# One written-out plan for the sixteen units of a linear-attention stage, with k's squares read from the gram products

## The diff under test

The step pattern goes. Each engine gets one list for all sixteen units, in an order that a list scheduler laid out, DMA issues included. Waits that the step pattern made superfluous (a ring buffer that is free, a bank that has been read) are now written as semaphore waits. The order of the convolution's six operations becomes the first pair's three shifts, then the second pair's.

The squares of k are no longer made on GpSimd and summed by TensorE: only q's are. For k, VectorE multiplies each gram product by the identity and sums along the row. The clamp of k's squares, and what hangs on it (the factors, GpSimd's power for the v scaling), so come after the gram product. The decays' four products over 6 rows become one over 24 rows and 512 columns, whose operand is block-diagonal; its rows come with four DMAs a unit in place of one.

```diff
@@ decays
-                    for q in range(4):
-                        mm = pe.matmul(bank[2][:, q * P:(q + 1) * P], unit_rows[:, u % 2, 1, q, :],
-                                       unit_rows[:, u % 2, 0, q, :], start=False, stop=q == 3)
-                    mm.then_inc(s["d"], 1)
+                    pe.matmul(bank[2][:, :], unit_rows[:, u % 2, 4, :], unit_rows[:, u % 2, 0:4, :],
+                              start=False, stop=True).then_inc(s["d"], 1)
@@ squares
-                    for i in range(3):
-                        mm = pe.matmul(bank[3][:, 256 + i:257 + i], sq[:, i * P:(i + 1) * P], ones[:, 0:1],
-                                       start=True, stop=True)
-                    mm.then_inc(s["ssq"], 1)
+                    pe.matmul(bank[3][:, 256:257], sq[:, 0:P], ones[:, 0:1], start=True, stop=True)\
+                        .then_inc(s["ssq"], 1)
@@ clamp, small
-                    dve.tensor_scalar(ssc[self.r][:, :], bank[3][:, 256:259], 4e-24, 0.25, ALU.max, ALU.mult)\
+                    dve.tensor_scalar(ssc[self.r][:, 2:3], bank[3][:, 256:257], 4e-24, 0.25, ALU.max, ALU.mult)\
                         .then_inc(s["ssc"], 1)
...
-                    dve.wait_ge(s["ssc"], u + 1)
+                    dve.wait_ge(s["gram"], u + 1)
+                    for t in range(NT):
+                        dve.tensor_tensor_reduce(out=sq[:, (1 + t) * P:(2 + t) * P], in0=bank[2][:, t * 256:t * 256 + P],
+                                                 in1=ident, scale=1.0, scalar=0.0, op0=ALU.mult, op1=ALU.add,
+                                                 accum_out=ssc[r][:, t:t + 1]).then_inc(s["small"], 1)
+                    dve.wait_ge(s["small"], 4 * u + 2)
+                    dve.tensor_scalar(ssc[r][:, 0:NT], ssc[r][:, 0:NT], 4e-24, 0.25, ALU.max, ALU.mult)\
+                        .then_inc(s["ssc"], 1)
+                    dve.wait_ge(s["ssc"], 2 * u + 2)
                     dve.reciprocal(issc[r][:, :], ssc[r][:, 0:NT]).then_inc(s["small"], 1)
@@ square
-                    pool.tensor_tensor(sq[:, :], kq[self.r][:, :], kq[self.r][:, :], ALU.mult).then_inc(s["sq"], 1)
+                    q = kq[self.r][:, 2 * P:3 * P]
+                    pool.tensor_tensor(sq[:, 0:P], q, q, ALU.mult).then_inc(s["sq"], 1)
@@ load_rows
-                sp.dma_start(unit_rows[:, u % 2, :, :, :].rearrange("p s q i -> p (s q i)"),
-                             sum_rows[u].rearrange("r s q i -> r (s q i)")).then_inc(s_rows[u % 2], 16)
+                sp.wait_ge(s["rows_set"], 2)
+                for q in range(4):
+
+                    own = slice(2 * SUM_PARTS * q, 2 * SUM_PARTS * (q + 1))
+                    sp.dma_start(unit_rows[own, u % 2, q:5:4 - q, :],
+                                 sum_rows[u, :, :, q, :]).then_inc(s_rows[u % 2], 16)
```

More of the change, by code:

```diff
@@ L49 @@
 SYSTEM_LAG, LAST_LAG = 1, 8
-UNIT_STEPS = NK + 1
 FIRST_TWO = 12
@@ L1444, in root @@
                         .then_inc(self.s["rms"], 1)
[L1449 to L1582, removed]
-                    m5.mask_z(dve, 4)
@@ L1585, in gpsimd_unit @@
[L1585 to L1605 removed]
+            front, middle, back = ([stage(u) for u in range(NK)] for stage in (Front, Middle, Back))
@@ L1607, in transfers @@
+            group = [Diagonals(g) for g in range(NK // GROUP)]
             def transfers(sp, load):
@@ L1629, in transfers @@
-                last = Diagonals(NK // GROUP - 1)
-                Front(NK - 1).store_systems(sp)
-                last.load(sp)
-                for u in (10, 12, 13):
-                    load("w_out", u)
-                last.store(sp)
-                last.load_inverses(sp)
-                for u in (11, 14, 15):
-                    load("w_out", u)
-            front = {NK - 1: Front(NK - 1)}
-            middle = {u: Middle(u) for u in range(NK - 5, NK)}
-            back = {u: Back(u) for u in range(NK - 7, NK)}
@@ L1643, in tensor_last @@
-            def tensor_last(pe):
+                load("w_mix", 2)
+                load("w_z", 2)
+                load("w_z", 3)
+                load("w_mix", 3)
+                load_rows(sp, 2)
+                front[0].store_systems(sp)
+                load("w_mix", 4)
+                load("w_z", 4)
+                load_rows(sp, 3)
+                load("w_mix", 5)
+                front[1].store_systems(sp)
+                load("w_z", 5)
+                group[0].load(sp)
+                load_rows(sp, 4)
@@ new lines, in transfers @@
+                load("w_mix", 6)
+                front[2].store_systems(sp)
+                load("w_z", 6)
+                load_rows(sp, 5)
+                load("w_mix", 7)
+                group[0].store(sp)
+                front[3].store_systems(sp)
+                load("w_z", 7)
+                group[0].load_inverses(sp)
+                group[1].load(sp)
+                load_rows(sp, 6)
+                load("w_mix", 8)
+                front[4].store_systems(sp)
+                load("w_z", 8)
@@ new lines, in transfers @@
+                load_rows(sp, 7)
+                load("w_mix", 9)
+                group[1].store(sp)
+                front[5].store_systems(sp)
+                group[1].load_inverses(sp)
+                load("w_z", 9)
+                group[2].load(sp)
+                load_rows(sp, 8)
+                load("w_mix", 10)
+                front[6].store_systems(sp)
+                load("w_z", 10)
+                load_rows(sp, 9)
+                group[2].store(sp)
+                load("w_out", 2)
@@ new lines, in transfers @@
+                group[2].load_inverses(sp)
+                load("w_mix", 11)
+                front[7].store_systems(sp)
+                load("w_z", 11)
+                group[3].load(sp)
+                load_rows(sp, 10)
+                load("w_out", 3)
+                load("w_mix", 12)
+                front[8].store_systems(sp)
+                load("w_z", 12)
+                load_rows(sp, 11)
+                group[3].store(sp)
+                load("w_out", 4)
+                group[3].load_inverses(sp)
@@ new lines, in transfers @@
+                load("w_mix", 13)
+                front[9].store_systems(sp)
+                load("w_z", 13)
+                group[4].load(sp)
+                load_rows(sp, 12)
+                load("w_out", 5)
+                load("w_mix", 14)
+                front[10].store_systems(sp)
+                load("w_z", 14)
+                load_rows(sp, 13)
+                group[4].store(sp)
+                load("w_out", 6)
+                group[4].load_inverses(sp)
+                load("w_mix", 15)
@@ new lines, in transfers @@
+                front[11].store_systems(sp)
+                load("w_z", 15)
+                group[5].load(sp)
+                load_rows(sp, 14)
+                load("w_out", 7)
+                front[12].store_systems(sp)
+                load("w_out", 12)
+                load_rows(sp, 15)
+                group[5].store(sp)
+                load("w_out", 8)
+                group[5].load_inverses(sp)
+                front[13].store_systems(sp)
+                load("w_out", 13)
+                group[6].load(sp)
@@ L1652, in tensor_last @@
-                back[10].attend(pe)
                 middle[12].merge_z(pe, 4)
@@ L1749, in scalar_last @@
                 back[14].keep_state(act)
+                back[12].keep_onT(act)
                 back[15].keep_state(act)
@@ L1752, in scalar_last @@
                 back[15].scale_v(act)
-                back[12].keep_onT(act)
                 back[14].out_squares(act)
@@ L1805, in vector_last, with gpsimd_units @@
                 back[15].normal(dve)
-            def gpsimd_last(pool):
-                last = Diagonals(NK // GROUP - 1)
-                last.invert(pool, 0)
-                last.invert(pool, 1)
-                last.invert(pool, 2)
-                last.invert(pool, 3)
+            def gpsimd_units(pool):
+                front[0].square(pool)
+                front[0].own_decay(pool)
+                front[0].powers(pool)
+                front[1].square(pool)
+                front[1].own_decay(pool)
+                front[1].powers(pool)
+                front[2].square(pool)
+                front[2].own_decay(pool)
+                group[0].invert(pool, 0)
+                group[0].invert(pool, 1)
+                front[2].powers(pool)
+                front[3].square(pool)
+                group[0].invert(pool, 2)
+                front[3].own_decay(pool)
+                group[0].invert(pool, 3)
+                front[3].powers(pool)
+                front[4].square(pool)
+                front[4].own_decay(pool)
+                group[0].spread(pool)
+                group[1].invert(pool, 0)
+                group[1].invert(pool, 1)
+                front[4].powers(pool)
+                front[5].square(pool)
+                group[1].invert(pool, 2)
+                front[5].own_decay(pool)
+                group[1].invert(pool, 3)
```

(80 more changed lines are left out.)

865 lines of the change are left out of this document (772 added, 93 removed).

## The program it belongs to

```python
mixed = einsum(x, W_qkv); z = einsum(x, W_z)
mixed = silu(conv of 4 taps over the sequence)     # 16 heads of q and k, 32 of v
q, k = l2n(q), l2n(k)                              # t / max(norm(t), 1e-12)
decay = exp(where(tril, gc_i - gc_j, 0)) * tril    # gc: running sum of the gates
A = -(einsum(k_beta, k) * decay) * strict
Tm = solve_triangular(eye - A, eye)                # inverse of a unit triangle
u = Tm @ v_beta;  kcd = Tm @ (k_beta * exp(gc))
# over the chunks, with a state S:
out_i = (q_i * exp(g_i)) @ S + (q_i @ k_i.T * decay) @ (u_i - kcd_i @ S)
# then: out_i * rsqrt(mean(out_i^2) + eps) * norm_w * silu(z), and the product with W_out
```

## Baseline

| what | before |
|---|---|
| time, median of 3 runs | 465.4 us (464.71 to 474.66) |
| time of the profiled execution | 463.78 us |
| its span on the slowest core | 462.0 us |
| spans of the 8 cores | 456.1 to 462.0 us |
| busy TensorE / VectorE / ScalarE / GpSimd | 358.5 / 304.3 / 220.8 / 167.0 us |
| granted TensorE clock, mean of the 8 cores | 0.852 to 0.872 |

### Its profile

One profiled execution on the slowest core, in us unless ns is written; L12 is line 12 of the kernel. 1 busy time (PEld: TensorE's weight loads), 2 busy tenths in 40 slices (PEclk: granted clock), 3 DMA queues, 4 the chain that ended last, 5 costly groups with the idle time before them and its releaser, 6 DMA issues.

```text
span 462.0 us, 10805 instructions; the slowest of 8 cores (456.1 to 462.0 us)
## 1 busy us (share of the span) xinstructions
PE 358.5 (78%) x4126; PEld 282.6 (61%) x4126; DVE 304.3 (66%) x822; ACT 220.8 (48%) x577; POOL 167.0 (36%) x365
## 2 busy tenths in 40 slices
PE   0185898754847375887699999999999997798954
PEld 0164675543635254676478778777787775686743
DVE  1787899985873436886665778777887775233532
ACT  1521544653223253542355656657666665455633
POOL 3201303301031511338382562744727547261120
PEclk9997755598887768988777899999999999779996
DMA  7886000000000003332523335144351211402000
GB/s 198 245 187 204 0 1 1 1 1 0 1 0 1 1 13 103 133 99 92 122 93 54 96 82 134 52 112 131 98 133 50 48 50 40 111 14 60 1 23 13
DMA packets 47555, 32.32 MB, mean 70 GB/s; under 512 B 28176, under 2 KB 39952, under 8 KB 47504
## 3 DMA queue, kind: packets, MB, share of 16 engines
q1 hardware_dynamic: 46736, 29.07, 23.2%
q0 software_dynamic: 624, 2.23, 1.8%
q10 hardware_dynamic: 144, 0.33, 0.3%
HBM read 26.06 MB, written 5.57 MB: 68 GB/s over the span
## 4 chain that ended last, share of the span: by engine, by line
POOL 21%; issue 17%; PE 12%; DMA 11%; DVE 9%; ACT 4%; POOLq 0%; ACTq 0%; SPq 0%; DVEq 0%
POOL tern L1123 6%; POOL arena L1120 6%; DMA inverses<-tern 4%; DMA arena<-inverses 4%; PE bank L862 3%; POOL hid L1037 2%; DVE cod L979 2%; DMA systems<-arena 2%; PE bank L537 2%; DMA tern<-systems 2%; PE bank L550 2%; POOL arena L1154 1%; DVE hh L601 1%; POOL softmax_space L1443 1%; POOL tern L1114 1%
## 5 line engine op out<-in xcount | busy, mean ns | idle before, releaser
L979 DVE SCALAR_TENSOR_TENSOR cod<-bank,taps,cod 128x128 f32<-128x128 f32 x192 | 74.1, 441 | 18.9 <-ACT cod L935 18.3
L862 PE MATMUL bank<-xnT,w_mix 128*128 128x256 f32 (+1 forms) x256 | 60.3, 388 | 3.5 <-DVE cod L979 3.5
L862 PEld LDWEIGHTS bank<-xnT,w_mix 128*128 128x128 f32 x256 | 48.1, 215 | 10.3 <-issue 4.2
L935 ACT ACTIVATE cod<-bank,taps 128x128 f32<-128x128 f32 (+1 forms) x64 | 24.9, 444 | 36.2 <-PE bank L862 28.0
L1123 POOL TENSOR_TENSOR tern<-tern,arena 64x14 f32<-64x14 f32 (+6 forms) x112 | 31.4, 280 | 8.8
L1120 POOL TENSOR_TENSOR arena<-tern 64x14 f32<-64x14 f32 (+6 forms) x112 | 30.2, 270 | 8.2
L1025 DVE SCALAR_TENSOR_TENSOR arena<-bank,softmax_space,act_s 128x128 f32<-128x128 f32 x64 | 18.0, 344 | 19.2 <-PE bank L926 19.2
L378 POOL TENSOR_SCALAR rstd<-mv 128x1 f32<-128x1 f32 x11 | 2.4, 218 | 73.9 <-DVE mv L354 73.9
L1042 POOL TENSOR_TENSOR softmax_space<-softmax_space,power 128x2 f32<-128x2 f32 x16 | 11.2, 701 | 46.5 <-DVE softmax_space L996 46.5
L1277 DVE COPY arena<-bank 32x128 f32<-32x128 f32 (+1 forms) x48 | 16.1, 336 | 15.9 <-PE bank L1213 14.5
L1252 ACT ACTIVATE arena<-bank 32x256 f32<-32x256 f32 x64 | 23.8, 373 | 4.3 <-PE bank L1230 3.2
(11 more groups left out here) (247 smaller groups left out, 1002.5 us busy)
## 6 DMA issues: line engine op xcount, KB each, us to landing
w_mix<-in_w_mix SPq DMA_DIRECT2D x16, 512.0 KB, 4.0
w_z<-in_w_z SPq DMA_DIRECT2D x16, 256.0 KB, 2.9
systems<-arena SPq DMA_DIRECT2D x16, 256.0 KB, 3.2
w_out<-in_w_out SPq DMA_DIRECT2D x14, 256.0 KB, 3.9
arena<-in_w_up SPq DMA_DIRECT2D x1, 1024.0 KB, 9.8
arena<-in_w_gate SPq DMA_DIRECT2D x1, 1024.0 KB, 12.5
arena<-in_w_down SPq DMA_DIRECT2D x1, 1024.0 KB, 17.7
arena<-in_up POOLq DMA_DIRECT2D x1, 1024.0 KB, 16.0
```

The costliest lines, as they stand in the source:

```text
L862: mm = pe.matmul(bank[pair][:, j * T + first:(j + 1) * T], w_mix[u % 2][:, k, c * P:(c + 1) * P], xnT[:, k, first:T], start=(k == 0), stop ...
L935: act.activation(cv[:, dst], bank[c // 2][:, src], ACT.Copy, scale=taps[:, u, c, TAPS - 1:TAPS]).then_inc(s["tap"], 1)
L979: dve.scalar_tensor_tensor(cv[:, dst], bank[c // 2][:, src], taps[:, u, c, TAPS - 1 - shift:TAPS - shift], cv[:, dst], ALU.mult, ALU.add). ...
```

## Timing with the edit

Faster: a run takes 1.0% less time than it did.

The changed kernel took 461.01 us, median of 7 runs (458.14 to 463.34), against 467.14 us (464.71 to 474.96) for the kernel before beside it. The ratio of comparable runs is 0.9895 with a 95% interval of 0.9853 to 0.9937: faster by 1.05%, some 4.9 us, where 15 us were forecast. In some executions the cores of one die run longer at a lower granted clock; the ratios are of executions without that, and in the profile of the products alone, which has such a die, either die gives the same steady unit.

The account below looks back on a forecast made before the run. TensorE was taken to set the pace in the steady linear stage; 5 us there, 5 us while only fronts run and 5 us at the stage's end sum to 15 us, 465.4 to 450 us, range 439 to 463 us.

Parts of the forecast that it names:

- 10 us for the order: Both ends of the linear stage: 5 us while only fronts run, 5 us from the last front's systems coming earlier.
- 5 us for the products: Steady linear stage: four fewer squares matmuls take 0.55 us off a unit, some 5 us over some nine units.
- an order alone gains nothing in the steady part: Steady linear stage: TensorE, busy 19.52 of 20 us, sets the pace, so only less TensorE work helps; reordering gains nothing.
- 5 us come from the drain: End of the stage: the last front's systems come about half a step earlier, priced at 5 us.
- The single product for the decays: Steady linear stage: one 512-column product moves as many columns as the four it replaces, so it was given nothing.
- The ramp: Some 80 us with only fronts running: closing half of a 20% gap, less six units' reductions, leaves about 5 us.
- the forecast's rival: Reductions before the gram bank's release stall two fixed-order queues some 1.5 us a unit, ending near 468 us; slower: chance 0.09.

## Looking back

### Why the prediction was right in its direction and wrong in its size

**The main cause of the outcome: the order gives the whole gain, and the new products add nothing on top of it.** With the squares and the decays put back and only the written-out order kept, the kernel took 456.35 us, 0.980 of the kernel before (0.975 to 0.985). With the products too it took 461.01 us, 0.9895 (0.985 to 0.994), and with the products alone on the old step pattern 460.75 us, 0.989 (0.984 to 0.994). Of 465.4 us these are 9.2 us for the order, 5.1 us for the products, and 4.9 us for both at once. That the products even take part of the order's gain back, some 4 us, rests on intervals that only just part (up to 0.9850, and from 0.9853).

A gain of 1% lies in the class within 2% of the kernel before, to which the forecast gave 0.25. The forecast counted 10 us for the order, at the two ends, and 5 us for the products in the steady part. Each total nearly came out alone, and adding them failed. For the order the near total was luck. The forecast said that an order alone gains nothing in the steady part, where TensorE is busy for 19.5 of 20 us, and there the order gained; it had 5 us come from the drain, the end of the stage behind the last front, and there the order lost. On the median core of the profiled executions the fronts (the way from the first projection to the last unit's tanh) gave 18.1 us where 10 were forecast, the drain lost 5.7 us where 5 were to be gained, and entry and end lost 2.5 us, which the forecast put at nothing; the core that decides then lay 7.1 us behind the median core, where it had lain 1.9 us behind.

**The steady part.** The step that an order alone gains nothing there failed; the term was 5 us, and nine units of 0.93 us less are 8.4 us. The products cut the unit from 14.63 to 13.92 us, near the forecast (0.71 against 0.55 us), but the order alone cut it to 13.87 us with the same matmuls and TensorE busy for 97.28 of 98 us. Busy time held exposed latency: from the end of the matmul before it to its own end, the product for the new state took 1.04 us a unit behind its producer and 0.43 us in the plan, which is the whole difference of a unit (14.62 to 14.00 us by this count). The Trainium skill, Perfetto Trace Analysis, Identifying the Most-Contended Engine, says that matmul busy time is no good measure of how near TensorE is to its limit, because pipelined matmuls look smaller in a trace, and points to the use of its peak rate and to the share of weight loads. The trace agrees that busy time is no good measure: it was 114.26 of 117 us before (98%) and yet a unit became shorter, while weight loads took 91.96 of the 117 us (79%), and 80.60 of 98 us (82%) with the order alone. The two gains do not add up, 13.70 us with both. The products alone had already cut the new state's 1.04 us to 0.76, a part of the same wait; and with both, TensorE is idle for 0.16 us a unit where it was idle for 0.02 with the order alone, with VectorE busy for 18.09 of 20 us. The single product for the decays, to which the forecast gave nothing, indeed saves nothing: 0.32 us of TensorE a unit, as the four.

**The ramp.** Forecast 5 us; the way from the first projection to the seventh unit's tanh fell from 77.1 to 70.3 us, median of the cores. The size was fair, but the reason was not. TensorE's idle time there went only from 15.6 to 14.2 us, where closing half the gap was forecast; and the forecast's own numbers, half of 20% of 80 us less six reductions of 0.9 us, leave 2.6 us and not 5. The gain is the order's: 69.6 us with the order alone, and 77.1 us, as before, with the products alone. With the reductions, the z projection waited 5.5 us for bank 2 on the slowest core in 165 to 245 us, against 1.9 us with the order alone. This is the forecast's rival, two queues in fixed order that stall each other, at about a third of the 1.5 us a unit that it was given (3.6 us over seven units), and the ramp became 0.7 us longer by all that the products bring.

**The drain.** Forecast 5 us gained; measured, from the last tanh to the stage's last product, 5.7 us lost on the median core (70.1 to 75.8 us) and 15.4 us on the slowest (66.3 to 81.8 us). This term missed by 10.7 us, about as much as the whole forecast missed by. Two things were wrong. The plan lets the fronts run one unit further ahead, and that unit is paid behind the last front. The traces count it: after the last tanh there are 28 products that read a state before, seven units of four, and 31 after, eight units but for one record. With the order alone there are 32, and its drain is 74.6 us, so this loss is the order's in the main. And the chain of the last inversion, which the forecast wanted started earlier, does not set the end of the changed kernel: with nearly all of the last two units' inversion left out, and its last piece moved ahead of another unit's root, the inverses came 7.4 us earlier behind the last system (19.9 against 27.3 us, medians of the cores), the stage still ended 58.1 us behind that system against 57.3 us, and the kernel took 458.49 us, 0.989 of the kernel before (0.981 to 0.998). Leaving out the work alone shows nothing: GpSimd then waited 8.02 us for VectorE at that root, and the inverses came only 2.0 us earlier. On the slowest cores the last systems left 13.8 us earlier and the stage ended 4.5 us earlier.

**The clock and the slowest core.** The drain of the slowest core ran at a granted clock of 0.84, that of the fastest at 0.95, so the slowest spent more of it at 1.2 GHz; in both, TensorE had run at a granted clock of 1.00 until past the last unit's tanh, and then had gaps, some 10 us in all in each window. These are windows of one core each, the slowest and the fastest of the profile after:

```profile
360.00:440.00 80.00, 69.69 (x1160) 55.65 (x1160) 33.38 (x109) 41.54 (x137) 28.25 (x75) 0.84 0.13 32
```

```profile
357.00:428.00 71.00, 61.41 (x1161) 49.61 (x1160) 32.63 (x109) 41.55 (x137) 28.30 (x75) 0.95 0.15 36
```

The work is the same (1160 and 1161 matmuls), and TensorE's busy time differs by 8.3 us of the 9 us between the windows. At the lower level for twice the missing share, that is 25.6 and 7.1 us, so 18.5 us of it cost some 9 us. The Trainium skill, TensorE: Matmul & The Clock Gate, Terms, puts the penalty of throttled time at about that time times the share of pulses lost, here one half; the trace agrees with 0.49. The forecast had no term for this, nor for the metric being the slowest of eight. Over all timed runs the slowest core lay 6.4 us behind the median core in the changed kernel, and 3.0 us with the order alone; the mean granted clock was 0.859 and 0.872. That the products cause the lower clock and the wider spread was not shown: it was measured beside them. The kernel before with only its last inversion shortened shows 5.3 us, too, against 2.7 us of the kernel before beside it, so a wide spread needs neither the plan nor the products.

**Entry and end.** Forecast nothing; the stage began 1.9 us later and the last block took 0.6 us longer on the median core. About 1.0 us of the former is there before 150 us, in code that the change does not touch; the kernel before with only its last inversion shortened has such a shift, too (1.1 us), so it says nothing about the change. The other 0.9 us is the change's own: GpSimd clears the block-diagonal row operand of the decays while VectorE writes the normalised input of the stage, and TensorE waits for that. Slowest cores, after and then before:

```profile
158.37 2.87 DVE L363 TENSOR_SCALAR xn<-x,mv,rstd 128x256 f32<-128x256 f32 x2
158.47 1.37 POOL L2712 MEMSET hl<- 64x1536 bf16 x1
159.79 1.30 POOL L2713 MEMSET low_sign<- 24x1280 bf16 x1
```

```profile
157.32 2.02 DVE L364 TENSOR_SCALAR xn<-x,mv,rstd 128x256 f32<-128x256 f32 x2
157.42 1.37 POOL L1941 MEMSET hl<- 64x1536 bf16 x1
```

The second of the two writes takes 1.33 us in each of the six profiled kernels that clear the operand, and 0.47 us in each of the five that do not.

**What stays open.** Which part of the products costs the plan its 4 us, beyond the 0.9 us of the clearing. With the squares' change alone on the plan the kernel took 0.9845 (0.979 to 0.990), with the decays' alone 0.9897 (0.986 to 0.993), with the order alone and only its row load split into four DMAs 0.986 (0.979 to 0.993), and with the whole change and four row issues moved behind the third unit's weights 0.987 (0.982 to 0.993). The interval with the decays' change lies clear of the order alone (0.975 to 0.985); the others overlap it. The order alone was not timed beside the whole change, only each beside the kernel before.

### What to carry to other kernels

Take apart a change that bundles an order with arithmetic: two gains that aim at the same wait do not add up, and the bundle can be worse than one half of it. When a plan moves the front of a pipeline ahead, count the units that remain behind the last front before crediting the gain, and test by leaving work out whether the chain at the end sets the end at all; look in the trace whether the chain did get shorter, since a queue in fixed order may wait as long for something else. A TensorE that is full by its busy time may still hold latency that another order hides; look at how long the same matmul takes right behind its producer and elsewhere. And look at what a change adds outside the loop: a clearing on another engine can hold up the stage's first input.

### What the runs showed of the hardware

An issue of a row load took SyncE's queue 0.70 us for each of the four pieces of six partitions, against 0.31 us (median) for the one load of six partitions before; the sixteen units' rows so take 64 x 0.70 = 45 us of that queue where they took 16 x 0.31 = 5 us:

```profile
L1103 SPq DMA_DIRECT2D low_sign<-sum_rows x64: 700/702/879, 176.8 to 348.3; - x64
```

A VectorE instruction over 128x256 elements that takes 0.41 us elsewhere in the changed kernel took 1.62 and 1.33 us beside GpSimd's two clearings of 1.37 and 1.30 us.

A program whose cores exchange nothing still has cores 12 us apart (446.2 to 458.2 us), and the slowest differs from run to run.
